# Pairs' stage of a soft expert layer: turned rows kept in DRAM from the pooling stage, and matmuls of constants placed in TensorE's waits

## The diff under test

`pool_pairs` also stores each chunk's turned rows to DRAM (`rowsT`, 512 KB a chunk), ahead of the loads of the first six units of expert weights on the same queue. At the end of `experts` all eight chunks are loaded again into two places of the ring (`xT`), in four transfers of 1 MB. `cross` no longer normalises, turns and saves the rows; GpSimd's addition of half the output bias to X moves from `cross` into `experts`. `keep_busy(bank, n)` is n matmuls of constants of 128x128 by 128x256, with no reader; it is called at eleven points ahead of a wait of TensorE. Some loops are unrolled.

```diff
+    def keep_busy(bank, n):
+        for _ in range(n):
+            nc.tensor.matmul(ps[:, bank, 0:D], ident[:, :], dW["d_Wq"][:, 0, :], start=True, stop=True)
 ...
 def slots(inst):
+            rowsT = nc.dram_tensor(f"rows_turned{inst}", (NCH, P, KD * CH), f32, kind="Internal").ap()
+            extra = sb("extra", [P, RING - KEPT - 1, 4 * F], stack=s3)
+            homes = [shared[:, :], extra[:, 0, :]]
+            xT = [homes[n // 4][:, n % 4 * KD * CH:(n % 4 + 1) * KD * CH].rearrange("p (k c) -> p k c", k=KD) for n in range(NCH)]
 ...
 def pool_pairs, sync:
+                    for n in range(NCH):
+                        sp.wait_ge(sem("nT_ready"), base + n + 1)
+                        sp.dma_start(rowsT[n], nT[:, n % 2, :, :].rearrange("p k c -> p (k c)")).then_inc(sem(f"nT_stored{n % 2}"), 16)
                     unit_loads(sp, inst, [ring[:, i, :] for i in range(KEPT)], range(KEPT))
 pool_pairs, scalar, turned(n, par):
+                        if n > 1:
+                            act.wait_ge(sem(f"nT_stored{n % 2}"), 16 * (inst * NCH // 2 + n // 2))
 pool_pairs, tensor:
+                    if not first:
+                        keep_busy(5, 10)        # ahead of the first turn
 ...
+                        keep_busy(5, 3)         # first only: ahead of each of the three waits for fold_dve
 ...
+                    keep_busy(6, 8)             # ahead of the second pass
 pool_pairs, vector, ahead of the second pass:
+                    for par in range(2):
+                        dve.wait_ge(sem(f"nT_stored{par}"), 8 * (inst + 1) * NCH)
 experts, sync, behind the load of y16:
+                    for n in range(0, NCH, 2):
+                        at = n % 4 * KD * CH
+                        sp.dma_start((shared[:, :] if n < 4 else extra[:, 0, :])[:, at:at + 2 * KD * CH].rearrange("p (a x) -> p a x", a=2),
+                                     rowsT[n:n + 2].rearrange("a p x -> p a x")).then_inc(sem(f"xT_loaded{n // 2}"), 16)
 experts, gpsimd:
+                    pool.wait_ge(sem("u_saved"), g0 + 1)
+                    for n in range(NCH):
+                        xc = X[:, n * TPC:(n + 1) * TPC, :]
+                        nc.gpsimd.tensor_tensor(xc, xc, bo_half[:, None, :].to_broadcast([P, TPC, D]), ALU.add).then_inc(sem("xbias_added"), 1)
 experts, tensor, behind down(g):
+                    keep_busy(4, 9)
                     pe.wait_ge(sem("slot_dve"), v0 + 5)
 ...
+                    keep_busy(4, 2)
                     pe.wait_ge(sem("slot_dve"), v0 + 6)
 ...
+                    keep_busy(4, 3)
                     pe.wait_ge(sem("slot_dve"), v0 + 8)
 cross, scalar:
-                        if not tail:
-                            turned(n + 3, 1 - par)
 cross, tensor:
-                    def score(n, par):
-                        pe.wait_ge(sem("nT_ready"), base + n + 1)
+                    def score(n):
+                        pe.wait_ge(sem(f"xT_loaded{n // 2}"), 16 * (inst + 1))
 ...
-                                nc.tensor.matmul(o, nT[:, par, k, t * P:(t + 1) * P], xq[:, k, :], start=(k == 0), stop=False)
+                                nc.tensor.matmul(o, xT[n][:, k, t * P:(t + 1) * P], xq[:, k, :], start=(k == 0), stop=False)
 ...
-                        if not tail:
-                            turn(n + 3, 1 - par)
 ...
-                    turn(0, 0)
-                    turn(1, 1)
+                    keep_busy(4, 8)
                     pe.wait_ge(sem("xb_loaded"), 16 * SPLITS * (inst + 1))
-                    score(0, 0)
-                    turn(2, 0)
-                    score(1, 1)
-                    steps_of(pe, step)
+                    score(0)
+                    score(1)
+                    for n in range(NCH):
+                        step(n, n % 2, n >= NCH - 2)
 cross, vector:
-                        if not tail:
-                            dve.wait_ge(sem("transposed"), base + n + 3)
-                            norm(n + 4, par)
 ...
-                    norm(0, 0)
-                    norm(1, 1)
-                    dve.wait_ge(sem("transposed"), base + 1)
-                    norm(2, 0)
                     shift(0, 0)
-                    dve.wait_ge(sem("transposed"), base + 2)
-                    norm(3, 1)
                     steps_of(dve, step)
 project, tensor:
+                    keep_busy(7, 20)
                     pe.wait_ge(sem("qkv_loaded"), 48)
```

More of the change, by code:

```diff
@@ L610, in slots @@
             rsum = sb("rsum", [P, 2], stack=s3)
-            pool_pairs(inst, n8, first, ring, nbuf, nT, zs, rsum)
+            rowsT = nc.dram_tensor(f"rows_turned{inst}", (NCH, P, KD * CH), f32, kind="Internal").ap()
+            pool_pairs(inst, n8, first, ring, nbuf, nT, rowsT, zs, rsum)
             xb = sb("xb", [1, SPLITS, PAIRS], bf16, stack=s3)
@@ L615, in slots @@
             xm = folded[:, KD * PAIRS:KD * (PAIRS + D)].rearrange("p (k d) -> p k d", k=KD)
-            experts(inst, ring, shared, zs, rsum, xq, xb, xm)
-            cross(inst, n8, nbuf, nT, xq, xb, xm)
+            extra = sb("extra", [P, RING - KEPT - 1, 4 * F], stack=s3)
+            homes = [shared[:, :], extra[:, 0, :]]
+            xT = [homes[n // 4][:, n % 4 * KD * CH:(n % 4 + 1) * KD * CH].rearrange("p (k c) -> p k c", k=KD) for n in range(NCH)]
+            experts(inst, ring, shared, extra, xT, rowsT, zs, rsum, xq, xb, xm)
+            cross(inst, n8, xT, rowsT, xq, xb, xm)
     def unit_order():
@@ L645, in unit_loads, with pool_pairs @@
                 sp.dma_start(dst.rearrange("p (j f) -> p j f", j=4), src).then_inc(sem(f"unit_loaded{u % RING}"), 16)
-    def pool_pairs(inst, n8, first, ring, nbuf, nT, zs, rsum):
+    def pool_pairs(inst, n8, first, ring, nbuf, nT, rowsT, zs, rsum):
         base, nbase = front
@@ L666, in _ @@
                 def _(sp):
+                    for n in range(NCH):
+                        sp.wait_ge(sem("nT_ready"), base + n + 1)
+                        sp.dma_start(rowsT[n], nT[:, n % 2, :, :].rearrange("p k c -> p (k c)")).then_inc(sem(f"nT_stored{n % 2}"), 16)
                     unit_loads(sp, inst, [ring[:, i, :] for i in range(KEPT)], range(KEPT))
+                    for par in range(2):
+                        sp.wait_ge(sem(f"nT_stored{par}"), 8 * (inst + 1) * NCH)
                 @block.scalar
@@ L684, in _ @@
                     turned(0, 0)
-                    with act.Fori(0, NCH // 2) as i:
-                        chunk(2 * i, 0)
-                        chunk(2 * i + 1, 1)
+                    for n in range(NCH):
+                        chunk(n, n % 2)
                     def weigh(n, par):
@@ L713, in _ @@
                         i.then_inc(sem("fold_pe"), 1)
+                        keep_busy(5, 3)
                         pe.wait_ge(sem("fold_dve"), 2)
@@ L839, in _, with experts @@
                     nc.vector.tensor_copy(zs[:, :, :], ps[:, 6:8, 0:PAIRS])
-    def experts(inst, ring, shared, zs, rsum, xq, xb, xm):
+    def experts(inst, ring, shared, extra, xT, rowsT, zs, rsum, xq, xb, xm):
         W = dW
         with ExitStack() as s5:
-            extra = sb("extra", [P, 4 * F], stack=s5)
-            slots = [ring[:, i, :] for i in range(KEPT)] + [shared[:, :], extra[:, :]]
+            slots = [ring[:, i, :] for i in range(KEPT)] + [shared[:, :]] + [extra[:, i, :] for i in range(RING - KEPT - 1)]
             aT = sb("aT", [P, KD, E], stack=s5)
@@ L885, in _ @@
                         nc.scalar.activation(ua[:, :, :, :], ua[:, :, :, :], ACT.Silu).then_inc(sem("silu_done"), 1)
+                @block.gpsimd
+                def _(pool):
+                    pool.wait_ge(sem("bo_step"), 1)
+                    pool.wait_ge(sem("u_saved"), g0 + 1)
+                    for n in range(NCH):
+                        xc = X[:, n * TPC:(n + 1) * TPC, :]
+                        nc.gpsimd.tensor_tensor(xc, xc, bo_half[:, None, :].to_broadcast([P, TPC, D]), ALU.add).then_inc(sem("xbias_added"), 1)
                 @block.tensor
@@ L988, in _ @@
                 def _(dve):
+                    if inst == 0:
+                        nc.vector.tensor_scalar(bo_half[:, :], bo_half[:, :], 0.5, None, ALU.mult).then_inc(sem("bo_step"), 1)
                     s = Steps(dve, sem("slot_step"), inst * 7)
@@ L1077, in _, with cross @@
                     nc.vector.tensor_copy(xm[:, :, :], ps[:, 3, :].rearrange("p (k e) -> p k e", k=KD)).then_inc(sem("slot_dve"), 1)
[L1079 to L1086, removed]
+    def cross(inst, n8, xT, rowsT, xq, xb, xm):
         with ExitStack() as s6:
@@ L1110, in _ @@
                         sp.dma_start(xb3[r:r + 1, :], xb[:, r, :]).then_inc(sem("xb_loaded"), 16)
-                    if inst == 1:
-                        ov = out.rearrange("a (n p) d -> (a p) n d", p=P)
-                        for n in range(NCH):
+                    for n in range(NCH):
+                        if inst == 1:
+                            ov = out.rearrange("a (n p) d -> (a p) n d", p=P)
```

(26 more changed lines are left out.)

## The computation

```python
def _L1_ffn_ref(x, slot_query, ...):              # 16 slots, 16 heads, 16 experts
    q = jnp.broadcast_to(slot_query, (Bx, NS, D))
    o = q + _mha(q, x, x, d_Wq, ..., d_Wo, d_bo)  # pooling: the slots attend to the tokens
    os = o.reshape(Bx, E, S, D)
    h = _layernorm(os, e_ln_g, e_ln_b)
    u = _silu(einsum('besd,edf->besf', h, e_W1) + e_b1)
    g = _silu(einsum('besd,edf->besf', h, e_Wg) + e_bg)
    y = einsum('besf,efd->besd', u * g, e_W2) + e_b2
    o = o + y.reshape(Bx, NS, D)
    return _mha(x, o, o, c_Wq, ..., c_Wo, c_bo)   # pairs: the tokens attend to the slots

x = x + 0.5 * _L0_ffn_ref(_layernorm(x), ...)
x = x + _L0_attn_ref(_layernorm(x), ...)
x = x + 0.5 * _L0_ffn_ref(_layernorm(x), ...)
x = x + 0.5 * _L1_ffn_ref(_layernorm(x), ...)     # slots(0)
x = x + _L1_attn_ref(_layernorm(x), ...)          # attention()
x = x + 0.5 * _L1_ffn_ref(_layernorm(x), ...)     # slots(1)
```

## Baseline

| | |
|---|---|
| time, median of 3 runs | 4109.44 us (4109.12 to 4109.79) |
| profiled execution, its own time | 4104.64 us |
| its span in the profile | 4102.7 us |
| TensorE busy (matmul) | 3869.0 us, 94% |
| VectorE busy | 3014.4 us, 73% |
| ScalarE busy | 2742.5 us, 67% |
| TensorE's granted clock, mean of the span | 0.955 |

### Its profile

The page is one execution under the profiler, slowest core; times in us unless marked ns, Lnnn a source line. Parts: engine busy times, 40 slices in busy tenths (PEclk is TensorE's granted clock), DMA queues, the critical chain, the costliest instruction groups (busy, mean ns, idle before and its releaser), DMA issues. The chain is left out here.

```text
span 4102.7 us, 73780 instructions
## 1 busy us (share of the span) xinstructions
PE 3869.0 (94%) x25940; PEld 1542.0 (38%) x25940; DVE 3014.4 (73%) x5717; ACT 2742.5 (67%) x5203; POOL 258.3 (6%) x361
## 2 busy tenths in 40 slices
PE   8985998888899999999999999999999999998878
PEld 5653665555322222222222222222222222224546
DVE  3249443247898899989899899998989998953426
ACT  1234212113539999999999999999999999995202
POOL 0001000011710000000000000000000000000001
PEclk9998998889869999999999999999999999999979
DMA  3000003621510110101101101101101011002361
GB/s 99 0 0 0 0 0 123 254 116 46 159 25 5 30 30 9 30 15 24 30 5 31 32 5 30 33 5 30 30 9 29 16 23 30 5 9 85 137 275 41
DMA packets 89495, 190.59 MB, mean 46 GB/s; under 512 B 21641, under 2 KB 49513, under 8 KB 86297
## 3 DMA queue, kind: packets, MB, share of 16 engines
q1 hardware_dynamic: 89240, 186.98, 14.9%
HBM read 164.49 MB, written 17.56 MB: 44 GB/s over the span
## 5 line engine op out<-in xcount | busy, mean ns | idle before, releaser
L1637 ACT ACTIVATE pb<-ps 128x512 f32<-128x512 f32 x4096 | 2127.9, 609 | 130.5 <-PE ps L1816 115.1
L1878 DVE TENSOR_REDUCE mp<-ps 128x1 f32<-128x512 f32 x2976 | 1906.9, 686 | 216.7 <-PE ps L1749 195.6
L1816 PE MATMUL ps<-q_high,k_high 64*128 64x512 bf16 x4096 | 1287.7, 379 | 0.0
L1811 PE MATMUL ps<-q_rest,k_rest 35*128 35x512 bf16 x4096 | 1226.0, 380 | 0.0
L1749 PE MATMUL ps<-k_high,q_high 64*128 64x512 bf16 x3472 | 1206.6, 380 | 0.4 <-ACT raised L1624 0.2
L1769 PE MATMUL ps<-pb,vst 128*32 128x512 f32 x8200 | 1092.1, 605 | 0.8 <-ACT pb L1637 0.8
L1811 PEld LDWEIGHTS ps<-q_rest,k_rest 35*128 35x128 bf16 x4096 | 305.4, 93 | 994.7 <-ACT pb L1637 841.8
L1749 PEld LDWEIGHTS ps<-k_high,q_high 64*128 64x128 bf16 x3472 | 324.8, 94 | 461.2 <-DVE mp L1878 292.6
L1816 PEld LDWEIGHTS ps<-q_high,k_high 64*128 64x128 bf16 x4096 | 382.8, 95 | 106.4 <-issue 0.3
L1624 ACT ACTIVATE raised<-ps 128x512 f32<-128x512 f32 x496 | 295.3, 595 | 141.1 <-PE ps L1749 141.1
L1876 DVE CUSTOM_DVE_ANT_0 raised<-ps,raised 128x512 f32<-128x512 f32 x496 | 340.5, 686 | 26.5 <-ACT raised L1624 6.7
(11 more groups left out here) (336 smaller groups left out, 2817.0 us busy)
## 6 DMA issues: line engine op xcount, KB each, us to landing
ring<-in_e_W SPq DMA_DIRECT2D x12, 2048.0 KB, 21.3
ring_again<-in_e_W SPq DMA_DIRECT2D x12, 2048.0 KB, 21.4
k_high<-qk_parts SPq DMA_DIRECT2D x60, 256.0 KB, 4.0
ring<-in_e_Wg SPq DMA_DIRECT2D x6, 2048.0 KB, 24.0
qk_parts<-part SPq DMA_DIRECT2D x32, 384.0 KB, 2.6
ring_again<-in_e_Wg SPq DMA_DIRECT2D x6, 2048.0 KB, 23.8
k_rest<-qk_parts SPq DMA_DIRECT2D x64, 128.0 KB, 4.4
invb<-inverse_sums SPq DMA_DIRECT2D x32, 256.0 KB
```

Of the source, the lines that this page charges most:

```text
L1637: nc.scalar.activation(pb[:, (4 * kt + j) % PRING, :], ps[:, SC + j, :], ACT.Exp).then_inc(sem("exp_done"), 1)
L1811: nc.tensor.matmul(ps[:, SC + j, :], k_rest[r:r + LOW_ROWS, b, keys], q_rest[r:r + LOW_ROWS, b, queries], start=True, stop=False)
L1816: nc.tensor.matmul(ps[:, SC + j, :], k_high[r:r + ROW_TILE, b, keys], q_high[r:r + ROW_TILE, b, queries], start=False, stop=True).then_inc ...
L1878: nc.vector.tensor_reduce(most, scored, AX.X, ALU.max).then_inc(sem("slot_used"), 1)
```

## Measured

| | before | after |
|---|---|---|
| time, median | 4109.79 us (4109.12 to 4111.52, 5 runs) | 4088.06 us (4087.27 to 4090.49, 5 runs) |
| profiled execution, its own time | 4104.64 us | 4087.27 us |
| its span | 4102.7 us | 4085.5 us |
| TensorE's granted clock, mean | 0.955 | 0.964 |

A forecast was written before the change was run, and what follows sets the result against it. TensorE bounds the passes over the chunks, a chain through VectorE their seams. Gains of 9 to 10 us a call, 19 for two, plus 1 to 2 at attention's start, less 2 in the first pooling: 4091 us, range 4079 to 4102.

The forecast's parts named there:

- A step of the pairs' stage keeps its length: Cross's later steps: no gain; without the 1.04 us turn, the 0.24 us wait for ScalarE becomes about 1.3 us.
- The experts' end gives 3 us a call: Experts' end into cross: eight records give back 1.8 us, projections about as much, less 0.5 for constants: 3 us.
- The pairs' first scores begin 2 to 3 us earlier: Entry of cross: with rows already loaded, first scores begin when the bias has landed, 2 to 3 us earlier.
- The third chunk's scores regain 4 us, of which half was counted: Third chunk's scores in cross: four groups at 2.08 us instead of 1.0, 4 us, half of it counted.
- The second pooling pass regains about 2 us: Second pooling pass, where the granted clock was 0.74: about 2 us regained.
- 1 to 2 us at the start of attention, less 2 in the first pooling: Attention's start gains 1 to 2 us; constants that lengthen short waits in the first pooling cost 2 us.
- The stores, the later weight loads and the 4 MB of rows hide: Moved transfers should hide, since the DMA is idle at the stretches they move into.
- The strongest way to the other side: Cross's steps: clock falls in the turn's idle place, about 4 us a chunk, 4153 us; slower by over 0.2%: chance 0.07.

## Looking back

### Why the prediction was right in the total and wrong in three terms

The forecast was 4091 us, in a range of 4079 to 4102; measured were 4088.06. The main cause is that TensorE idled at the seams between the stages' passes, fell to its lower clock, and entered the next pass on it; the change fills those waits with matmuls of constants and lets the pairs' scores begin with rows that are already there. The constants alone made the kernel before 11.0 us faster (ratio 0.9970, 0.9958 to 0.9982), the rows alone made no difference that can be told (0.9995, 0.9986 to 1.0004), and both together 21.7 (0.9954). In the traces the second pooling pass became 3.9 and 3.7 us shorter in the two calls, the experts' end 3.2 and 3.1, and the entry of the pairs' stage 3.2 and 3.0. The Trainium skill, "TensorE: Matmul & The Clock Gate", "Part 1: The HAM clock gate", says that an idle TensorE is gated to 1.2 GHz and a busy one runs at 2.4; the traces agree, with eight records at 3.78 us behind idle time and 1.99 behind constants.

Point by point:

- *A step of the pairs' stage keeps its length, since the turn of the rows fills a wait.* Right: 10.75 us before, 10.74 after; the wait for ScalarE's save rose from 0.24 to 1.11 us. The removed 1.04 us of TensorE a chunk, and the normalising and saves of VectorE and ScalarE, were off the path.
- *The experts' end gives 3 us a call.* Right: 3.2 and 3.1.
- *The pairs' first scores begin 2 to 3 us earlier, when the bias has landed.* Right in size: 3.2 and 3.0 us. But the prediction gave it to the rows alone. With the rows alone the scores started 3.0 and 3.6 us sooner and ran at the low clock, which cost 8.0 and 4.1 us up to the first value matmul; the gain needs the constants as well.
- *The third chunk's scores regain 4 us, of which half was counted.* Wrong, the step that failed. None of the constants stands at those scores' wait. Also, in the first call there was nothing to regain: before, behind the same 2.72 us of idle time, four records took 1.10 us there, and 2.05 in the second call, from which the forecast was read. In the change the second and third chunks' scores wait 2.7 us each for the shift of the chunk before and run partly low: 4.1 us lost up to the first value matmul in the first call, and no change in the second. With constants in those two waits the first value matmul came 4.7 and 4.6 us sooner, and the kernel took 4081.46 us.
- *The second pooling pass regains about 2 us.* Too small: 3.9 and 3.7. In the second call 1.7 us of it lie between the pass's first transposes and its first sums (3825.09 to 3830.57 before, 3816.65 to 3820.41 after), and 2.0 in the sums behind them (37.8 to 35.8 us up to the experts' first matmul), all of it in the first chunk's 16 records (5.60 to 3.62 us).
- *1 to 2 us at the start of attention, less 2 in the first pooling.* Wrong in sign at both places, and without effect as a whole. Attention's entry grew by 1.0 us, and the first call's first pooling pass became 1.9 shorter; without the constants there, at the three waits for VectorE that open the first call's pooling and at the second call's first turn the kernel took 4088.87 us, the same as with them. Taken together they outlast their waits by what the higher clock gives back.
- *The stores, the later weight loads and the 4 MB of rows hide.* Right. From the experts' first matmul to the end of the last wait for weights are 89.7 us before and after, in the second call (3868.37 to 3958.04, 3856.24 to 3945.95). Up to the last weight matmul the experts' run is 1.1 us longer; with the constants alone, without the moved transfers, it was 3.1 longer, so this is not shown to be the transfers' cost.
- *The strongest way to the other side, a clock that falls in the steps as the turn's place goes idle, 4153 us.* It did not come in the steps: their stretches are at 1.00 in the trace with 17.7 us of TensorE's busy time in 20, where they had 19.4 to 19.7. Ahead of them something like it did: with the third chunk's turn gone, the wait ahead of the second chunk's scores grew from 1.64 to 2.67 us, and groups of four records there rose from 1.13 us to as much as 2.08. How much of that the missing turn caused stays open, since with the constants alone, the turn in place and the wait at 1.64 us, two of these groups rose as well (1.93 and 1.81 us).

That the total came out is in part luck, since the missed terms were of both signs: 4 us too much for the third chunk's scores and 4.1 lost around them in the first call, against 3.6 too little for the second pooling pass, and a first pooling pass of the first call that came out 1.9 shorter where 2 longer was forecast. Those 1.9 us are no firm gain either: in the trace of the kernel with the score waits filled, whose code is the same up to there, they were 0.3.

### What to carry to other kernels

Look for a low granted clock where an engine waits between two passes, and price it by the same matmul at either level in the same trace. Here constants paid where they ended before the awaited value landed (3.2 and 3.1 us at the experts' end); where they started late and outlasted the wait, they delayed the next work by about what they gave it (4088.87 us without five such groups, 4088.06 with them). Before crediting removed work, read what its engine waits for right behind it: where that wait ends on another engine, as here on ScalarE's save (0.24 to 1.11 us), the wait can grow and the step stay.

### What the runs showed of the hardware that was not expected

A single wait of 2.7 us can bring the clock down: in the change, with 2.67 us of idle ahead of them, the second chunk's scores in the pairs' stage went from 1.37 to 2.08 us for four records within the chunk, and with 0.31 us of idle left they took 1.10. With the constants alone, 1.64 us ahead of the same chunk was followed by groups of 1.10, 1.93 and 1.81 us. But repeated short waits in the steps (1.11 us in each 10.74) left it at 1.00. And the same wait has not always the same price: in the kernel before, the third chunk's first scores took 1.10 us for four records in the first call and 2.05 in the second, both behind 2.72 us of idle time, and the stretch from the first scores to the first value matmul took 23.4 us in the first call and 27.6 in the second, with the same instructions. The Trainium skill, "TensorE: Matmul & The Clock Gate", "Loop structure matters more than you think", shows a loop that waits for a transfer ahead of each matmul, which then runs cold. The traces agree at the entry of the pairs' stage: with the rows alone the first scores followed 6.14 us of idle time, ended by the bias's transfer, and took 2.02 to 2.08 us for four records, and that stretch was 31.7 us, against 22.8 at the best, with the waits filled.
